# Issuing the q_hi copies of the Q stack from ScalarE instead of SyncE

**Profile.** How to read it: one execution, slowest core, us unless ns; L and a number is a source line. 1 busy time by engine, 2 the same in 40 slices (tenths; PEclk the granted TensorE clock), 3 DMA queues, 4 the chain that set the end, 5 groups by cost and what they waited for, 6 DMA issues and landing times.

```text
span 543.7 us, 11282 instructions
## 1 busy us (share of the span) xinstructions
PE 491.2 (90%) x3018; PEld 388.4 (71%) x3018; DVE 342.1 (63%) x1584; ACT 354.4 (65%) x1301; POOL 311.5 (57%) x309
## 2 busy tenths in 40 slices
PE   2890669889999999969999999999999999989997
PEld 2660446558887878858887888888888888767686
DVE  2642487877676667736685767666776666557463
ACT  4520467698777687648775877777777876678500
POOL 0630236486759385725658474938583855467652
PEclk9996795799999999999999999999999999989999
DMA  8599968987455675554546845577555655520002
GB/s 308 189 190 134 204 197 247 237 213 136 60 77 84 133 178 79 84 99 156 75 60 99 206 88 78 83 155 158 77 84 103 132 78 79 98 78 25 36 19 77
DMA packets 38953, 66.51 MB, mean 122 GB/s; under 512 B 7272, under 2 KB 7400, under 8 KB 38896
## 3 DMA queue, kind: packets, MB, share of 16 engines
q1 hardware_dynamic: 38896, 65.90, 59.1%
HBM read 30.76 MB, written 8.39 MB: 72 GB/s over the span
## 4 chain that ended last, share of the span: by engine, by line
PE 75%; DMA 9%; SPq 5%; DVE 3%; issue 3%; POOL 3%; ACT 1%; DVEq 0%; POOLq 0%; ACTq 0%
PE bank L726 17%; PE bank L728 15%; PE bank L727 15%; PE bank L840 9%; PE bank L750 8%; PE bank L764 6%; DMA q_stack<-q_hi 4%; DMA w_raw<-in_L_ffn_W 3%; PE bank L778 3%; SPq L249 3%; PE bank L734 2%; DMA xin<-in_x 2%; SPq L245 2%; POOL xin L339 1%; DVE scores L566 1%
## 5 line engine op out<-in xcount | busy, mean ns | idle before, releaser
L345 POOL TENSOR_TENSOR probs<-probs,z_inv 128x512 f32<-128x512 f32 x128 | 142.6, 1115 | 167.0 <-DVE z_inv L574 166.7
L438 ACT ACTIVATE probs<-scores,neg_max 128x129 f32<-128x129 f32 x512 | 200.3, 398 | 22.1 <-DVE neg_max L566 21.3
L566 DVE CUSTOM_DVE_ANT_0 scores<-bank,mask_bf 128x128 f32<-128x128 f32 x512 | 118.0, 287 | 64.8 <-PE bank L750 57.6
L492 ACT COPY probs_t<-bank 128x512 f32<-128x512 f32 x128 | 74.3, 581 | 63.4 <-PE bank L840 63.4
L750 PEld LDWEIGHTS bank<-k_stack,q_stack 96*128 96x128 f32 x512 | 76.9, 197 | 33.6 <-issue 23.3
L438 ACT ACTIVATION_READ_ACCUMULATOR probs<-scores,neg_max 128x1 f32 x512 | 98.7, 193 | 0.0
L750 PE MATMUL bank<-k_stack,q_stack 96*128 96x128 f32 x512 | 77.3, 276 | 17.8 <-DMA q_stack<-q_hi 16.9
L840 PE MATMUL bank<-ident_sb,probs 128*128 128x128 f32 x512 | 82.9, 286 | 7.1 <-POOL probs L345 7.0
L840 PEld LDWEIGHTS bank<-ident_sb,probs 128*128 128x128 f32 x512 | 55.8, 145 | 8.8 <-POOL probs L345 8.1
L726 PE MATMUL bank<-wp_hi,o_hi 128*128 128x512 f32 x128 | 54.0, 422 | 5.0 <-DVE o_lo L597 5.0
L726 PE MATMUL bank<-xn_hi,wq_hi 128*128 128x512 f32 x128 | 57.8, 452 | 0.5 <-DVE xn_lo L550 0.5
(11 more groups left out here) (74 smaller groups left out, 770.4 us busy)
## 6 DMA issues: line engine op xcount, KB each, us to landing
q_stack<-q_hi SPq DMA_DIRECT2D x64, 256.0 KB, 6.7
xin<-in_x SPq DMA_DIRECT2D x8, 1024.0 KB, 7.6
w_raw<-in_L_ffn_W SPq DMA_DIRECT2D x8, 1024.0 KB, 9.3
q_stack<-q_lo SPq DMA_DIRECT2D x32, 256.0 KB, 5.7
xres<-in_x SPq DMA_DIRECT2D x8, 1024.0 KB, 5.5
out<-xres SPq DMA_DIRECT2D x32, 256.0 KB, 6.3
wkv_raw<-in_L_xattn_Wkv SPq DMA_DIRECT2D x2, 1024.0 KB, 9.4
wq_raw<-in_L_xattn_Wq SPq DMA_DIRECT2D x1, 1024.0 KB, 10.6
```

What stands on the lines that cost most here:

```text
L345: nc.gpsimd.tensor_tensor(probs[j % 4][:, :, 0:M], probs[j % 4][:, :, 0:M], z_inv[:, j % 4, :].unsqueeze(2).to_broadcast([P, HG, M]), ALU. ...
L438: last = nc.scalar.activation(probs[j % 4][:, h, :], scores[j % 2][:, h, :], ACT.Exp, bias=neg_max[:, j % 4, h:h + 1], scale=-1.0, accum_o ...
L492: nc.scalar.copy(probs_t[j // 2 % 2][:, :, at:at + P], bank[PT_BANK[j % 2]][:].rearrange("p (h n) -> p h n", h=HG)).then_inc(pt_ready, 1)
L566: last = nc.vector.tensor_tensor_reduce(out=scores[j % 2][:, h, 0:M], in0=bank[S_BANK[j % 2]][:, h * M:h * M + M], in1=mask_bf[(k + c) % 2 ...
```

**Starting point.**

| what | value |
|---|---|
| median of 3 runs | 543.38 us (541.24 to 544.73) |
| span of the profiled execution | 543.7 us |
| PE busy | 491.2 us, 90% |
| ACT busy | 354.4 us, 65% |
| DVE busy | 342.1 us, 63% |
| POOL busy | 311.5 us, 57% |
| the one DMA queue, share of 16 engines | 59.1% |
| chain that ended last | PE 75%, DMA 9%, SPq 5%, DVE 3%, issue 3%, POOL 3%, ACT 1% |

**Task.**

```python
def _L0_xattn_ref(x, context, mask, Wq, Wkv, Wproj, bproj):
    q = (x @ Wq).reshape(B, N, H, d).transpose(0, 2, 1, 3)
    kv = (context @ Wkv).reshape(B, M, 2, H, d)
    ...
    attn = jnp.einsum('bhnd,bhmd->bhnm', q, k) * scale
    attn = softmax1(jnp.where(mask[:, None, :, :], neg, attn))   # one more column of zero
    out = jnp.einsum('bhnm,bhmd->bhnd', attn, v)
    return out.transpose(0, 2, 1, 3).reshape(B, N, C) @ Wproj + bproj

def _L0_ffn_ref(x, W, b, ids, weights):
    out = jnp.einsum('k,kod,bsd->bso', weights, W[ids], x)
    return out + jnp.einsum('k,ko->o', weights, b[ids])

x = x + jnp.tanh(g_xattn[0]) * _L0_xattn_ref(_layernorm(x), ctx_1024, mask, Wq, Wkv, Wproj, bproj)
x = x + jnp.tanh(g_ffn[0]) * _L0_ffn_ref(_layernorm(x), ffn_W, ffn_b, ids, weights)
```

**Patch.** ScalarE issues the two copies of q_hi (blocks 0 and 2 of the stack) itself, right behind its write of q_hi, on its own DMA queue. It first waits for its own write, and for the scores that still read the block. SyncE waits for q_lo alone and issues the copy of block 1.

```diff
             def copy_q(c, g):
 
-                wait_apart(sp, qh_ready, 4 * c + g + 1)
                 wait_apart(sp, ql_ready, 4 * c + g + 1)
-                for block_no, part in enumerate((q_hi, q_lo, q_hi)):
-                    sp.dma_start(q_stack[D * block_no:D * block_no + D, HG * g:HG * g + HG, :].bitcast(F32),
-                                 part[g % 2][:].bitcast(F32)).then_inc(q_in[g], 16)
+                sp.dma_start(q_stack[D:2 * D, HG * g:HG * g + HG, :].bitcast(F32),
+                             q_lo[g % 2][:].bitcast(F32)).then_inc(q_in[g], 16)
...
                 nc.scalar.copy(q_hi[g % 2][:], bank[src][:]).then_inc(qh_ready, 1)
+                first = isinstance(c, int) and c == 0
+                act.wait_ge(qh_ready, 4 * c + g + 1)
+                if first:
+                    act.wait_ge(s_wqs, 2)
+                else:
+                    act.wait_ge(st_mm, UNITS * (c - 1) + T * g + T)
+                for rows in (slice(0, D), slice(2 * D, 3 * D)):
+                    act.dma_start(q_stack[rows, HG * g:HG * g + HG, :].bitcast(F32),
+                                  q_hi[g % 2][:].bitcast(F32)).then_inc(q_in[g], 16)
```

**After the run.** The edit cost 1.2% of the run time.

| | before | after |
|---|---|---|
| median | 543.38 us | 549.67 us (547.38 to 551.36, 7 runs) |
| ratio, after to before | | 1.0122, 95% interval 1.0091 to 1.0153 |
| span of the profiled execution | 543.7 us | 548.6 us (its own time 551.36 us) |

A forecast was written before the change was run, and what follows sets the result against it. TensorE was taken to bound the kernel from about 110 us on, and before that a mixed chain of DMA landings, SyncE's issues and VectorE. The sum 543.4 - 2.4 + 0.5 gave about 541.5 us, range 536 to 547 us.

The forecast's parts named there:

- ScalarE has room, and a push of 1.2 us is mostly absorbed; 0.5 us of loss.: Steady part: ScalarE gains 1.2 us of issues per group, mostly absorbed as exponentials run two units ahead; 0.5 us loss allowed.
- The 49.6 us of waiting that the forecast named: Steady part: ScalarE spends 49.6 us waiting for TensorE's transposes, named beside the claim that the added issues still fit.
- SyncE saves 2.4 us of the setup.: Setup: two groups on the chain cost SyncE about 0.6 instead of 1.8 us each, so adapter loads start 2.4 us sooner.
- The landing that the forecast held fixed: Before about 110 us: one q_stack copy's landing of 23.43 us hardly changes, with the same bytes and q_lo still queued.
- The other side: ScalarE's issues and waits hold TensorE about 0.3 us in some 28 groups, 8 us, ending at 549; slower by over 1%: 0.14.

**Why the prediction was wrong.**

The forecast was no change, 541.5 us with a range up to 547, and the kernel took 549.67 us. The main cause of the measured slowdown is the place where ScalarE's issues fall, not their number. Of the 32 groups (four per chunk of tokens) five carry it: the four that are written in step 0, while the first chunk's attention runs, and the one right ahead of the loop's jump back. With these five and one more (the same group of the loop's second turn, where no time was lost) back on SyncE, and the other 26 on ScalarE, the kernel took 542.40 us, no slower than before (ratio 0.9975, 0.9939 to 1.0012).

A unit below is the attention of four heads for 128 tokens, 16 units to a step. The time between two units is taken between ScalarE's moves of their transposed probabilities.

- **"ScalarE has room, and a push of 1.2 us is mostly absorbed; 0.5 us of loss."** This is the step that failed, by where it was applied. It was worked out from stretches in which TensorE hardly stops, and there it held: over 110 units of the loop and behind it the profile of after takes 0.7 us more, which is within scatter (the last 79 units took 264.5 to 266.0 us over the profiles, and 264.6 and 265.5 in the two with no issue of ScalarE's in them). The 49.6 us of waiting that the forecast named is over 320 us, so about 9 us in 60 against the 6 us added. Where ScalarE issues there it falls 1.5 us behind (the lag of after behind before goes 2.4, 3.9, 3.9, 2.4 us over four units) and has caught up two units later. The forecast priced nothing for step 0, where TensorE stands waiting for probabilities, so each issue is on the path: exponentials, VectorE's reciprocals of their sums (z_inv), GpSimd's division and TensorE's transposes all shift by it. From the first to the last unit of step 0, profiles with ScalarE's issues in it took 51.3 us in the mean of three, those without 47.4 in the mean of four: 3.9 us, three groups of about 1.3 us, with two issues of 0.62 us in each.
- **What wasn't looked for: what stands behind the issues in ScalarE's program.** In the last unit of step 0 that is wf_hi, the high part of the adapter's matrix, and its low part wf_lo, q_lo and TensorE's transposes of x hang on it in that order. The time from this unit to the next grew from 7.6 us to 11.3. With the two issues merely moved behind wf_hi it was 7.6 us again, and the kernel took 547.56 instead of 549.67 us (the intervals of the two times overlap). Of the 3.7 us, 1.4 is the wait for q_lo (1.89 against 0.51 us), and 2.3 is TensorE being busy for longer (9.39 against 7.05 us) at a lower clock. In the profile of after TensorE had stood idle for 1.8 and 1.9 us ahead of two stretches in which the granted clock was partly at its lower level of 1.2 GHz (0.66 over 115 to 120 and over 125 to 130 us, 1.00 before), and the six projection matmuls behind the wait start mostly 0.43 us apart, where they started 0.23 us apart. That the longer stop brought the lower clock is inferred from the two going together, in this profile and in the one with all later copies on ScalarE (10.2 us, clock 0.83).
- **Also not looked for: the jump back.** In the profile of after ScalarE issued its copies and then did nothing for 7.8 us (9.09 less its issues), where without issues ahead of the jump it waits 2.73 us, for TensorE. That makes it later than VectorE, whose stall of 5.5 us used to set the pace, and it costs 1.4 us (18.6 against 17.2 us in the means). The Trainium skill ("Runtime: NRT & Kernel Launch", Instruction fetch mechanics) says that a taken branch out of the window held on chip forces a fetch of the target over DMA. The trace agrees in this much: two packets of an instruction queue show in 242 to 244 us of after and two in 238 to 239 us of before, between ScalarE's or VectorE's last work and its next. That the fetch stands behind ScalarE's own copies (the DMA view shows the engines over nine tenths busy in most slices from 237 to 244 us) is argued, not shown: fetch and traffic weren't separated. In the two kernels that differ by these issues, the first such packet moves at 236 to 237 us with them, when the DMA engines are full, and at 228 to 229 us without, ahead of the traffic.
- **"SyncE saves 2.4 us of the setup."** Not shown as a gain of the kernel. With the first chunk's copies alone on ScalarE the ratio is 1.0001 (0.9967 to 1.0034). SyncE did issue the third adapter load sooner, at 59.2 to 60.6 us in five profiles with the first chunk's copies on ScalarE, against 62.7 and 66.3 us in two with them on SyncE. That didn't reach the end. Nor was the lead of 4.1 us seen between the traces of before and after the work of these copies: with the first chunk issued as before and the later ones from ScalarE, the first scores started at 53.0 us, as in after (53.1), and not at 57.4 as in the profile of before, and the first movement of probabilities came at 68.9 us, against 71.6 and 67.5. So most of it was scatter of one execution. The landing that the forecast held fixed, 23.43 us in before, is 18.55 us there with the copies issued the same way. The Trainium skill ("DMA: Bandwidth & Descriptors", Issuing engines are not separate DMA queues) says that issuing from several engines saves only the sequencer's time to initiate, since all transfers share the same DMA engines. The ratio of 1.0001 is in line with that, though it doesn't test the shared engines.
- **The other side was named** as ScalarE's issues holding TensorE for 0.3 us in each of 28 groups, 549 us. The time is near, and the direction right, but that is luck: the mechanism isn't that one, since with 28 groups still on ScalarE the kernel took 545.01 us.

The three places add to 3.9 + 3.1 + 1.4 = 8.4 us, from means over profiles. With only the later copies moved, the kernel took 8.0 us more than before, and with all moved 6.3. Whether the difference is a small gain of the first chunk's copies stays open; moving those alone gave no gain beyond the interval.

**What to carry to other kernels.**

An engine's slack in the steady part says nothing of what an added issue costs in a start, a hand-over or a loop's jump: price it in each stretch by whether the bottleneck engine stands waiting there. When an issue is put into a compute engine's program, look at the next instruction behind it and who waits for that; here moving two issues behind one copy gave back 3.7 us, from 11.3 to 7.6 us between two units. And line up two traces by a mark that both have once per unit, and look at more than one profile before believing a lead at the start: here the same start-up code gave first scores at 57.4 and at 53.0 us.

**What the runs showed of the hardware.**

- A DMA issue of 256 KB within SBUF holds ScalarE's program for 0.62 us, as it held SyncE's for 0.60 (medians); with their wait, two issues put 1.36 us between the write and the next exponential.
- At the loop's jump back VectorE stalled for 5.5 to 5.6 us in three profiles in which nobody held it. ScalarE did nothing for 7.8 us after issuing two copies ahead of its own jump, in four profiles alike (idle 9.01 to 9.09 us with the issues in it).
- In the profile of after, a wait of TensorE of 1.89 us that ended at 124.7 us went with a granted clock of 0.66 over the 5 us from 125 us; stops of 0.51 us at the same place, before the change and with the issues moved behind wf_hi, left it at 1.00.
